# Soft mixture of experts: the second product with 64 slots stationary, two experts in the array's column halves

**Profiler page.** How to read it: one execution, slowest core, us unless ns; L and a number is a source line. 1 busy time by engine, 2 the same in 40 slices (tenths; PEclk the granted TensorE clock), 3 DMA queues, 4 the chain that set the end, 5 groups by cost and what they waited for, 6 DMA issues and landing times.

```text
span 234.2 us, 3397 instructions
## 1 busy us (share of the span) xinstructions
PE 210.8 (90%) x1161; PEld 138.3 (59%) x1161; DVE 133.9 (57%) x362; ACT 124.6 (53%) x272; POOL 61.3 (26%) x147
## 2 busy tenths in 40 slices
PE   3888988996789899999977799989999999998994
PEld 2553665675358695575655487765445454454894
DVE  3787869799899957858988865610110201102353
ACT  3858997531467866896532575768064280641000
POOL 6443886015624202983016500000000000000000
PEclk9999997999999999999999999999999999999999
DMA  6304000300420000000500000000230503200122
GB/s 196 102 4 137 1 3 3 90 3 0 148 77 3 0 3 0 1 2 13 171 0 1 0 3 0 3 0 0 89 91 0 156 23 89 93 1 0 48 67 67
DMA packets 13630, 9.89 MB, mean 42 GB/s; under 512 B 1597, under 2 KB 11942, under 8 KB 13614
## 3 DMA queue, kind: packets, MB, share of 16 engines
q1 hardware_dynamic: 13388, 9.53, 13.6%
q10 hardware_dynamic: 226, 0.16, 0.3%
HBM read 8.56 MB, written 1.07 MB: 41 GB/s over the span
## 4 chain that ended last, share of the span: by engine, by line
PE 78%; DVE 10%; ACT 3%; issue 2%; DMA 2%; POOL 1%; ACTq 1%; DVEq 0%; POOLq 0%
PE bank L560 48%; PE bank L887 10%; PE bank L744 4%; PE bank L797 3%; PE bank L733 2%; PE bank L909 2%; PE bank L812 2%; DMA vec_nat<-ffn_slot_norm_gamma_dram 1%; PE bank L697 1%; PE bank L818 1%; PE bank L843 1%; PE bank L866 1%; DVE bst L1188 1%; DVE hh L1258 1%; DMA rsm<-ksm 1%
## 5 line engine op out<-in xcount | busy, mean ns | idle before, releaser
L1452 DVE SCALAR_TENSOR_TENSOR seg_e<-bank,vecT,gbT 128x512 f32<-128x512 f32 x8 | 6.0, 751 | 53.5 <-PE bank L560 53.5
L887 PE MATMUL bank<-slotsT,w_sb 128*128 128x512 f32 (+1 forms) x64 | 25.8, 554 | 0.2 <-ACT zsT L1136 0.2
L560 PE MATMUL bank<-xnT,winT 128*128 128x512 f32 x48 | 23.0, 607 | 0.9 <-ACT BT L1050 0.9
L1136 ACT ACTIVATE zsT<-bank,vecT 128x512 f32<-128x512 f32 x16 | 10.7, 688 | 23.3 <-PE bank L887 23.3
L473 POOL TENSOR_TENSOR root<-root,neg_half 128x2 f32<-128x2 f32 (+1 forms) x24 | 20.4, 849 | 2.0
L887 PEld LDWEIGHTS bank<-slotsT,w_sb 128*128 128x128 f32 x64 | 11.6, 190 | 13.5 <-issue 11.4
L1316 DVE SCALAR_TENSOR_TENSOR xcT<-bank,convw,xcT 128x510 f32<-128x510 f32 (+2 forms) x24 | 17.3, 736 | 3.6 <-ACT xcT L1047 3.3
L1087 ACT ACTIVATE seg_e<-bank 128x512 f32<-128x512 f32 x24 | 13.3, 601 | 10.5 <-PE bank L560 10.3
L560 PE MATMUL bank<-snT,CTr 128*128 128x512 f32 x32 | 15.4, 602 | 1.4 <-ACT CTr L1040 1.4
L560 PE MATMUL bank<-xn2tok,seg_m 128*128 128x129 f32 x128 | 16.0, 278 | 0.5 <-ACT seg_m L1101 0.5
L560 PEld LDWEIGHTS bank<-xn2tok,seg_m 128*128 128x128 f32 x128 | 15.0, 191 | 1.6 <-ACT seg_m L1101 0.8
(11 more groups left out here) (175 smaller groups left out, 425.9 us busy)
## 6 DMA issues: line engine op xcount, KB each, us to landing
w_sb<-in_L_ffn_w_dram SPq DMA_DIRECT2D x16, 256.0 KB, 3.1
mods_bc<-mod_dram SPq DMA_DIRECT2D x4, 320.0 KB, 3.6
xin<-in_L_attn_x_dram SPq DMA_DIRECT2D x4, 256.0 KB, 3.2
out_dram<-x1tok SPq DMA_DIRECT2D x8, 128.0 KB, 1.8
mods_bc<-mod_dram SPq DMA_DIRECT2D x4, 192.0 KB, 3.5
eo<-in_L_attn_in_proj_w_dram SPq DMA_DIRECT2D x1, 384.0 KB, 4.2
eo<-in_L_wmod_dram SPq DMA_DIRECT2D x1, 256.0 KB, 4.7
eo<-n_L_ffn_slot_embeds_dram SPq DMA_DIRECT2D x1, 256.0 KB, 3.2
```

The costliest lines, as they stand in the source:

```text
L560: return nc.tensor.matmul(o, lhsT, rhs, start=start, stop=stop)
L887: nc.tensor.matmul(bank[k][:, b0 * S:], w1_sb[j][:, tile_cols(k)], slotsT[:, it * 2 + j, b0:, :].rearrange("p b s -> p (b s)"), start=b0 = ...
L1136: A(act_h[j][k // 2][:, k % 2, :], bank[k][:, :], ACT.Gelu, bias=vecT[:, bass.ds(it * 2 * HC + (RB1 + j * HC + k), 1)]).then_inc(gelu_done ...
L1452: V.scalar_tensor_tensor(eoT[:, :, j, :], bank[4 + j][:, :].rearrange("p (b s) -> p b s", b=B), vecT[:, bass.ds(it * 2 + (RB2 + j), 1)], g ...
```

**Starting point.**

| what | value |
|---|---|
| time, median of 3 (lowest to highest) | 235.78 us (234.44 to 237.71) |
| span of the profiled execution | 234.2 us |
| PE busy | 210.8 us (90%) |
| DVE, ACT, POOL busy | 133.9, 124.6, 61.3 us |
| mean granted TensorE clock | 0.993 |
| transposes of the expert stage (L909), 32 | 4.2 us |
| second product's operation on VectorE (L1452), 8 | 6.0 us |
| copies to `eo` (L1142), 8 | 4.3 us |

**Computes.**

```python
slots = jnp.einsum('bnd,bnes->besd', xn, dispatch)          # 8 x 8 experts x 64 slots x 128
h = jnp.einsum('besd,edh->besh', slots, w1) + b1[None, :, None, :]     # 128 -> 512
h = jax.nn.gelu(h, approximate=False)
eo = jnp.einsum('besh,ehd->besd', h, w2) + b2[None, :, None, :]        # 512 -> 128
eo = eo.reshape(b, e * s, DIM)
out = jnp.einsum('bmd,bnm->bnd', eo, combine)
...
x = x + gb * ffn(h, ...)     # gb: one row of 128 for each sequence
```

**Modification.** The second product now keeps 64 slots (one sequence of one expert) stationary and streams the 128 columns of a w2 chunk. The first expert of a pass writes partitions 0 to 63, the second 64 to 127, so the result lies as `eo` needs it, and the transposes, their copies and `gbT` go. VectorE adds b2 and multiplies with the gate in two operations on each half of the sequences, both operands broadcast over the partitions by new loads into `seg_e`. The gate rows are clamped together with those of the first layer. The w2 loads wait for the whole second product, the w1 loads for their own first product alone. The combine starts by sequences, and division, addition and store go by tile of 128 tokens.

```diff
@@ -136,10 +136,8 @@
         cs = sb("cs", [P, B])
         cs_t = sb("cs_t", [P, B])
         g_all = sb("g_all", [P, 1])
-        gbT = sb("gbT", [P, B])
         mod_rows = sb("mod_rows", [B, 6, P])
-        sgn_T = sb("sgn_T", [P, B])
-        sgn_r = sb("sgn_r", [B, P])
+        sgn_r = sb("sgn_r", [B, 2, P])
 
         slotsT = sb("slotsT", [P, E, B, S])
         x1tok = sb("x1tok", [P, B * NT, P])
@@ -271,19 +269,21 @@
         w2_sb = two("w2_sb", [P, HC, P])
 
         act_h = [zsT[0], zsT[1]], [xcT[0], xcT[1]]
-        eoT = seg_e[0][:, 0:2, :].rearrange("p a (b e s) -> p (a b) e s", e=2, s=S)
+
+        gate_bc = seg_e[0][:, 0:2, :].rearrange("p a (b d) -> p (a b) d", d=P)
+        b2_bc = seg_e[0][:, 2, :].rearrange("p (m d) -> p m d", d=P)
         w1_in = sem("w1_in", 16)
         w2_in = sem("w2_in", 16)
         hid_ps = sem("hid_ps", HC)
         gelu_done = sem("gelu_done", HC)
-        eoT_ps = sem("eoT_ps")
-        eoT_done = sem("eoT_done")
-
+
+        s_rows_bc = ctx.enter_context(nc.semaphore("s_rows_bc"))
+        eo_sum = ctx.enter_context(nc.semaphore("eo_sum"))
         eo_ps = ctx.enter_context(nc.semaphore("eo_ps"))
         eo_done = ctx.enter_context(nc.semaphore("eo_done"))
         comb_out_ps = sem("comb_out_ps", NT)
-        y_out = sem("y_out")
-        y_sent = sem("y_sent", 16)
+        y_out = sem("y_out", NT)
+        y_sent = sem("y_sent", 16 * NT)
         rden_done = ctx.enter_context(nc.semaphore("rden_done"))
         rden = two("rden", [P, NT])
 
...
@@ -403,26 +403,43 @@
 
             pipeline(sp, [((4, 3, 2, 5), next_x), ((6, 7, 8, 9), next_mods), ((0, 1, 10, 11), send_parts)])
 
-            def load_w(j, it):
+            def load_w1(j, it):
 
                 sp.dma_start(w1_sb[j][:, :], w1[bass.ds(it * 2 + j, 1), :, :].rearrange("o d h -> d (o h)")
                              ).then_inc(w1_in[1][j], 16)
+
+            def load_w2(j, it):
+
                 sp.dma_start(w2_sb[j][:, :, :],
                              w2[bass.ds(it * 2 + j, 1), :, :].rearrange("o (c p) d -> p (o c) d", p=P)
                              ).then_inc(w2_in[1][j], 16)
 
             for j in range(2):
-                load_w(j, 0)
+                load_w1(j, 0)
+            for j in range(2):
+                load_w2(j, 0)
+
+            wait(sp, slotsT_done, 0, PASSES - 1)
+            sp.dma_start(gate_bc, mod_dram[:, 5 * P:6 * P].rearrange("(o b) d -> o b d", o=1).broadcast_to((P, B, P))
+                         ).then_inc(s_rows_bc, 16)
+            for e in range(2):
+                sp.dma_start(b2_bc[e * S:(e + 1) * S, :, :],
+                             b2.rearrange("(o m e) d -> o e m d", o=1, e=2)[:, e, :, :].broadcast_to((S, MT, P))
+                             ).then_inc(s_rows_bc, 16)
             for it in range(E // 2 - 1):
                 for j in range(2):
                     wait(sp, hid_ps, j, it)
-                    wait(sp, eoT_ps, j, it)
-                    load_w(j, it + 1)
+                    load_w1(j, it + 1)
+
+                sp.wait_ge(eo_ps, 2 * (it + 1))
+                for j in range(2):
+                    load_w2(j, it + 1)
             for it in range(B // 2):
                 for j in range(2):
-                    wait(sp, y_out, j, it)
-                    sp.dma_start(out_v[:, bass.ds((it * 2 + j) * NT, NT), :],
-                                 x1tok[:, of_batch(it * 2 + j), :]).then_inc(y_sent[1][j], 16)
+                    for n in range(NT):
+                        wait(sp, y_out, j, it, n + 1)
+                        t = (it * 2 + j) * NT + n
+                        sp.dma_start(out_v[:, bass.ds(t, 1), :], x1tok[:, bass.ds(t, 1), :]).then_inc(y_sent[1][j], 16)
             for j in range(2):
                 wait(sp, y_sent, j, B // 2 - 1)
 
@@ -593,8 +610,8 @@
                 mm(bank[7][0:B, 0:3 * P], cs[:, :], wmod_sb[:, 0:3 * P], stop=False)
                 mm(bank[7][0:B, P:2 * P], one.broadcast_to((P, B)), one.broadcast_to((P, P)), start=False)
                 mm(bank[4][0:B, 0:3 * P], cs[:, :], wmod_sb[:, 3 * P:6 * P], stop=False)
-                mm(bank[4][0:B, P:2 * P], one.broadcast_to((P, B)), one.broadcast_to((P, P)), start=False)
-                mm(bank[7][:, 3 * P:3 * P + B], wmod_sb[:, tile_cols(5)], cs[:, :]).then_inc(s_pe0, 1)
+                mm(bank[4][0:B, P:2 * P], one.broadcast_to((P, B)), one.broadcast_to((P, P)), start=False
+                   ).then_inc(s_pe0, 1)
 
             def t_wo():
 
@@ -889,56 +906,43 @@
                                          start=b0 == 0, stop=True, skip_group_check=True).then_inc(hid_ps[1][j], 1)
 
             def outputs(it):
-                for j in range(2):
-                    wait(pe, w2_in, j, it)
-                    wait(pe, gelu_done, j, it)
-
-                    wait_before(pe, eoT_done, j, it)
+
+                if it >= 2:
+                    pe.wait_ge(eo_done, 2 * (it - 1))
+                for g in range(2):
+                    o = bank[4 + 2 * (it % 2) + g]
                     for k in range(HC):
-                        q = mm(bank[4 + j][:, :], w2_sb[j][:, k, :], act_h[j][k // 2][:, k % 2, :],
-                               start=k == 0, stop=k == HC - 1)
-                    q.then_inc(eoT_ps[1][j], 1)
-
-            def t_outputs(it):
-                for j in range(2):
-                    wait(pe, eoT_done, j, it)
-
-                if it:
-                    pe.wait_ge(eo_done, it * 2)
-                for b in range(B):
-                    q = nc.tensor.transpose(bank[6 + b // 4][:, tile_cols(b % 4)],
-                                            eoT[:, b, :, :].rearrange("p e s -> p (e s)"), ident[:, :])
-                    if b % 4 == 3:
-                        q.then_inc(eo_ps, 1)
-
-
-            hidden(0)
-            outputs(0)
-            for it in range(E // 2 - 1):
-                hidden(it + 1)
-                t_outputs(it)
-                outputs(it + 1)
-            t_outputs(E // 2 - 1)
-
-            def combine(b, chunks):
+                        if g == 0:
+                            for j in range(2):
+                                wait(pe, w2_in, j, it)
+                                wait(pe, gelu_done, j, it, k + 1)
+                        for b in range(4):
+                            for j in range(2):
+                                at = (4 * g + b) * S
+                                q = nc.tensor.matmul(o[j * S:(j + 1) * S, tile_cols(b)],
+                                                     act_h[j][k // 2][:, k % 2, at:at + S], w2_sb[j][:, k, :],
+                                                     start=k == 0 and b == 0, stop=k == HC - 1,
+                                                     skip_group_check=True)
+                    q.then_inc(eo_ps, 1)
+
+            for it in range(E // 2):
+                hidden(it)
+                outputs(it)
+
+            def combine(b):
                 j, it = b % 2, b // 2
                 for n in range(NT):
-                    for m in chunks:
+                    for m in range(MT):
                         q = mm(bank[2 * j + n][:, 0:P + 1], combT[:, b, m, tile_cols(n)], eo[:, b, m, :],
                                start=m == 0, stop=m == MT - 1)
-                    if m == MT - 1:
-                        q.then_inc(comb_out_ps[1][j], 1)
-
-            pe.wait_ge(eo_done, E - 2)
+                    q.then_inc(comb_out_ps[1][j], 1)
+
             pe.wait_ge(s_eo_ones, 1)
-            for b in range(2):
-                combine(b, range(MT - 1))
-            pe.wait_ge(eo_done, E)
-            for b in range(2):
-                combine(b, [MT - 1])
-            for b in range(2, B):
+            for b in range(B):
+                if b % 4 == 0:
+                    pe.wait_ge(eo_done, E - 1 + b // 4)
                 wait_before(pe, y_out, b % 2, b // 2)
-                combine(b, range(MT))
+                combine(b)
 
 
         @block.scalar
@@ -1132,21 +1136,13 @@
                     for k in range(HC):
                         wait(act, hid_ps, j, it, k + 1)
 
-                        wait_before(act, eoT_ps, j, it)
+                        if it:
+                            act.wait_ge(eo_ps, 2 * it)
                         A(act_h[j][k // 2][:, k % 2, :], bank[k][:, :], ACT.Gelu,
                           bias=vecT[:, bass.ds(it * 2 * HC + (RB1 + j * HC + k), 1)]).then_inc(gelu_done[1][j], 1)
 
-            def copy_eo(it):
-                for g in range(2):
-                    act.wait_ge(eo_ps, it * 2 + (g + 1))
-                    A(eo[:, 4 * g:4 * g + 4, bass.ds(it, 1), 0:P].rearrange("p b m d -> p b (m d)"),
-                      bank[6 + g][:, :].rearrange("p (b d) -> p b d", b=4), ACT.Copy).then_inc(eo_done, 1)
-
-            gelus(0)
-            for it in range(E // 2 - 1):
-                gelus(it + 1)
-                copy_eo(it)
-            copy_eo(E // 2 - 1)
+            for it in range(E // 2):
```

(45 more changed lines are left out.)

**After the run.** The kernel now needs 1.1% less time.

The changed kernel takes 233.0 us (median of 8 runs), the kernel before 236.16 us in the same comparison: a ratio of 0.9888, 95% interval 0.985 to 0.9925, so 1.1% faster. The difference of the medians is 3.2 us (1.3%).

What follows compares the result with a forecast made beforehand. The prediction took TensorE's own time to bound the kernel behind the dispatch stage. Its terms summed as 235.8 - 5.1 + 1.2 - 0.5 = 231.4 us; it predicted 231.5 us, range 229.5 to 234.0.

Steps and rivals of the forecast that it cites:

- The likeliest case it named, within 2%: Whole kernel: a time within 2% of the kernel before, chance 0.51, against 0.42 for faster and 0.07 for slower.
- A short matmul costs half when the column halves alternate: Second product: with heads alternating between column halves as in the scan, a matmul costs 53 to 60 ns, taken as 56.
- a lost overlap through weight loads: Second product: halves wait for their weight loads, 14.7 us a pass, about 261 us in all; half lost, about 246 us.
- The price is 0.3 us a pass: Second product: 128 short matmuls take 7.2 us a pass, 0.3 us above 6.87 us, 1.2 us over four passes.
- The combine starts unbroken: Start of the combine: batches 0 to 3 are ready while 4 to 7 are computed, hiding VectorE's operations of about 0.75 us.
- 0.3 us off the end: End of the kernel: stores by tile save about 0.3 us.
- 0.2 us in the set-up: Set-up: the dropped gate columns save maybe 0.2 us.

**Why the prediction was right, and where its terms were off.**

The prediction said 231.5 us, 229.5 to 234.0; measured were 233.0 us, a ratio of 0.9888 (0.985 to 0.9925) to the 236.16 us before. The likeliest case it named, within 2%, came true.

**The main cause.** TensorE works without a gap in the expert stage, so whatever leaves its instruction stream leaves the time. Taken out were the transposes of three passes (2.6 us), the last pass's idle time and bare transposes (1.96 us), a wait in the combine (0.5 us) and 0.6 us of the end; given back were 1.1 us in the second product and 0.6 us in the first. The sum in the trace is -4.0 us. The transposes themselves are 3.7 of the 5.7 us taken out, so half of the net gain is theirs (3.7 less the 1.7 us given back) and half, 2.0 us, is the edges of the last pass. It was put to the test: the changed kernel with eight transposes a pass put back on TensorE alone took 235.69 us, 1.0054 (1.0009 to 1.0098) of the kernel before, and its trace showed 0.87 us more in each pass, nothing absorbed. Of the edges, the end by tile alone, in the kernel before, shortened the stage by 0.7 us (ratio 1.0029, 0.9976 to 1.0083), and the changed kernel made to wait for all expert output ahead of the combine had 1.6 us of its stage's 4.0 us gone: neither edge carries the gain alone, and in the traces neither is nothing.

**"A short matmul costs half when the column halves alternate": right, and all else hangs on it.** The prediction took 56 ns for a matmul of 128 columns with 64 stationary, 7.2 us a pass, from 16 instructions of the scan. Measured: 55.8 ns over a pass (7.14 us for 128), 54.6 ns in steady pace. With both experts written to one half (their products summed, the other half left unwritten), everything else the same, a pass's second product took 14.12 us and the kernel 260.62 us; the prediction's price for products whose halves don't overlap, 14.7 us a pass and about 261 us, was close. Where the prediction named a lost overlap through weight loads as the danger, none was seen: the loads ran beside the matmuls (6.96 us of loads within 7.13 us). The Trainium skill, page "TensorEngine Tiling (Array Packing)", section "Key Properties", says that different tiles can load weights and multiply in parallel; by that rule the time is halved, and the trace agrees (two starts within 0.01 us, 0.109 us for the pair).

**"The price is 0.3 us a pass": short by a term.** The prediction compared the second product alone and gave it 1.2 us over four passes; it came to 1.1 us. It left out that TensorE has to go over from whole-array to half-array matmuls and back, and part of that falls on the first product: 7.06 us for 16 matmuls that took 6.87 us. With six whole-array transposes put one by one into a pass, the pass grew by 2.46 us; less the 0.109 us of each transpose, a change cost 0.15 us. Two of them in each pass are 0.30 of the 0.46 us by which a pass (14.20 us) exceeds the same columns with whole arrays (2 x 6.87 us); most of the rest, 0.12 us, is the pace, 64 pairs at 0.109 us against a quarter of the 0.43 us that 512 columns take. The Trainium skill, on the same page and in the same section, says that changing the tiling mode drains TensorE; the 0.15 us is in line with it, though no run tells a drain from a weight load that can't be hidden.

**"The combine starts unbroken": right.** The four sequences of the first half of the product are ready at 210.37 us, 2.0 us before its second half ends, and no gap stands ahead of the combine. Made to wait for all eight, TensorE idled 1.6 us there, which is VectorE's two operations of 0.69 us and their hand-over. This hidden hand-over is a part of the gain, since the kernel before paid it in another form: 0.89 us idle and 1.06 us of transposes.

**"0.3 us off the end": 0.6 us.** With one tile left after the last matmul instead of two, and a store of 64 KB instead of 128 KB, 3.2 us became 2.6 us; the changed end in the kernel before gave the same 2.6 us.

**"0.2 us in the set-up": open.** The changed kernel reached its first second-product 0.67 us earlier (162.65 against 163.32 us), but the eight profiled kernels reached that stage between 161.35 and 165.84 us, in no order of their set-up code, so one pair shows nothing.

**The sum.** For the last stage the prediction's terms add up to -4.2 us (5.1 off, 1.2 on, 0.3 off the end), and the trace shows -4.0: that they agree so well is in part luck, since 0.5 us too little for the two products is offset by 0.3 us too little for the end. Its sum of 231.4 us lies 1.6 us under the measurement: 0.4 us is the kernel before, 235.78 us when the forecast was made and 236.16 us in the comparison, 0.2 us these terms, 0.2 us the set-up, and 0.8 us is what the medians (-3.2 us) fall short of the stage. The same 0.8 us is missing between spans at the same granted clock, so it lies ahead of the stage; no run shows whether the change costs it or chance.

**What to carry to other kernels.**

Where TensorE bounds a stage, a layout in which its product comes out as the next one needs it is worth the transposes' full time (3.7 us here) less what the shorter matmuls add (1.7 us), even if it multiplies the instructions by eight, provided that two products with 64 stationary columns go to different column halves. Count the changes between half and whole array as a term of their own (here 0.15 us each, and 0.41 us for a lone transpose that takes 0.109 us among others) and keep matmuls of one kind together. Cut the last product so that its consumer can start on the first half while the second is computed: without that the stage took 1.6 us more.

**What the runs showed of the hardware.**

Grouping four products by half (eight instructions in one, then eight in the other) cost 18% of the second product, 8.42 instead of 7.14 us a pass, and not the double: in the trace a matmul of the other half started at 181.74 us, ahead of three that stand before it in the program (181.85, 181.96 and 182.07 us).

Weight loads of 64 columns, one for each matmul, ran beside the matmuls for a whole second product of the changed kernel. The columns are the window, its length, busy times of PE, PEld, DVE, ACT and POOL with their instructions, the granted clock, and the DMA share and rate:

```profile
176.86:183.99 7.13, 7.13 (x129) 6.96 (x129) 1.39 (x2) 0.69 (x1) 0.00 (x0) 1.00 0.13 39
```

The granted clock ahead of the last stage differs from run to run: the three kernels shown here have the same code there. A window of the changed kernel (columns as above, the clock is the third from the end):

```profile
33.00:40.00 7.00, 5.61 (x31) 4.00 (x31) 6.46 (x12) 6.20 (x11) 5.16 (x7) 0.76 0.01 4
```

The same window of the changed kernel with eight transposes a pass put back:

```profile
33.00:40.00 7.00, 5.40 (x39) 3.38 (x38) 6.63 (x11) 5.70 (x11) 4.80 (x6) 1.00 0.02 6
```

And an earlier one of the changed kernel with its second product grouped by half:

```profile
16.00:19.00 3.00, 3.00 (x5) 1.44 (x6) 1.23 (x6) 2.44 (x12) 0.54 (x2) 0.50 0.17 29
```

In the first a part of the stretch was at 1.2 GHz, in the second none; the third was at 1.2 GHz for all of 16 to 19 us, where the changed kernel was at 2.4 GHz. The two profiles with that early low stretch (grouped by half, and the kernel before with its end by tile) reached the last stage at 165.84 and 165.07 us, the two with full clock throughout (transposes put back, and the late combine) at 161.35 and 161.72 us, the other four between 162.65 and 163.86 us. This is a spread of 4.5 us, more than the change gives, and why stage lengths were compared rather than spans. Executions of the one kernel before show it too: seven at a mean granted clock of 1.000 spanned 231.9 to 233.3 us, seven at 0.978 spanned 236.2 to 237.7 us. What TensorE did ahead of the stretch doesn't explain it here: from 10 to 16 us it was busy for 4.58 us in the grouped kernel, whose clock then fell, and for 4.59 us with the transposes put back, whose clock stayed.
